# Key tiles of heads 1 to 7 of a graph attention layer: cleared by GpSimd and filled by small transfers, and a new tile order in the first head

### What does this kernel compute?

```python
h = jnp.maximum(_layernorm(x, axis=-1), 0.0)
...
q = (h @ W_q.T).reshape(b, n, H, HD).transpose(0, 2, 1, 3)
k = (h @ W_k.T).reshape(b, n, H, HD).transpose(0, 2, 1, 3)
v = (h @ W_v.T).reshape(b, n, H, HD).transpose(0, 2, 1, 3)
edge_bias = jnp.einsum('bij,h->bhij', edge, W_e[:, 0])
scores = jnp.einsum('bhid,bhjd->bhij', q, k) / math.sqrt(HD) + edge_bias
scores = jnp.where(adj_mask[:, None], scores, -jnp.inf)
attn = jax.nn.softmax(scores, axis=-1)
```

### What was edited?

VectorE makes only the key tile of head 0, in two halves: the first from the copied part of k, the second straight from PSUM, and both ahead of the copy of k's second half. For heads 1 to 7, GpSimd clears the key tile (a memset of the half adjacency tile, after mask, sum and the first part of k are done), and a transfer of 16 rows (32 KB) from SBUF to SBUF brings the head's 16 rows of k. These seven transfers stand on the sync engine's queue ahead of the stores of the parts. In head 0 the row tiles go 0, 2, 1, 3, 4 and so on instead of 0, 1, 2, 3, 4; ScalarE copies row tile 2 before `q_bits(1)` and row tile 3 before `q_bits(2)`, and TensorE makes each low part one row tile later. The mask of tile 7 is made by VectorE after `k_bits(2)` instead of before the first maximum.

```diff
     def max_order(h):
-        return [0, 2, 3, 4, 1, 5, 6, 7] if h else list(range(T))
+        return [0, 2, 3, 4, 1, 5, 6, 7] if h else [0, 2, 1, 3, 4, 5, 6, 7]
...
# sync engine
+            sp.wait_ge(k_part, 1)
+            for h in range(1, H):
+                sp.wait_ge(k_zero, h)
+                sp.dma_start(kh[h][h * HD:(h + 1) * HD, :], parts[h * HD:(h + 1) * HD, 1, 0, :]).then_inc(k_in[h - 1], 16)
             for s in range(2):
                 sp.wait_ge((k_part, q_part)[s == 0], PARTS)
                 sp.dma_start(scratch[s].rearrange("k r n -> r k n"), parts[:, s, :, :]).then_inc(parts_out, 16)
...
# GpSimd
             for g in range(2):
                 norm(2, g)
+            pool.wait_ge(k_part, 1)
+            for h in range(1, H):
+                wait_mask(pool, h)
+                pool.wait_ge(adj_sum, h + 1)
+                nc.gpsimd.memset(adjN[:, h, HALF:N], 0.0).then_inc(k_zero, 1)
             pool.wait_ge(mneg_ready, 2)
...
# ScalarE
-            q_bits(1)
-
             for h in range(H):
                 if h >= 2:
                     wait_fold(act, h - 2, FOLDS - 1)
                 for n, t in enumerate(max_order(h)):
-                    if (h, n) == (0, 3):
-                        q_bits(2)
                     if t >= DIRECT:
                         to_sbuf(folds[:, h % 2, t - DIRECT, :], "max", h, t)
+                    if h == 0 and n in (1, 3):
+                        q_bits(n // 2 + 1)
...
# TensorE
             for h in range(H):
-                pe.wait_ge(k_head, h + 1)
+                if h:
+                    pe.wait_ge(k_in[h - 1], 16)
+                else:
+                    pe.wait_ge(k_head, 2)
                 for n, t in enumerate(max_order(h)):
-                    if (h, n) == (0, 1):
+                    if (h, n) == (0, 2):
                         pe.wait_ge(taken_out, 2)
                         take_out(1, 1)
                         take_out(0, 1)
-                    if (h, n) == (0, 3):
+                    if (h, n) == (0, 4):
                         pe.wait_ge(q_part, 1)
                         take_out(1, 2)
                         take_out(0, 2)
...
# VectorE
+            V.tensor_scalar(kh[0][:, 0:HALF], parts[:, 1, 0, 0:HALF], headm[:, 0:1], None, ALU.mult).then_inc(k_head, 1)
+            u = wait_full(dve, "k", 0)
+            V.tensor_scalar(kh[0][:, HALF:N], u[:, HALF:N], headm[:, 0:1], None, ALU.mult).then_inc(k_head, 1)
             k_bits(0)
 
-            def head_keys(*heads):
-                for h in heads:
...
-                    V.tensor_scalar(kh[h], parts[:, 1, 0, :], headm[:, h:h + 1], None, ALU.mult).then_inc(k_head, 1)
-
-            head_keys(0)
-            mask(7)
...
                 direct_max(h, 1)
                 if h == 0:
                     k_bits(2)
-                    head_keys(1)
                     dve.wait_ge(adj_sum, T)
                     V.reciprocal(re, esum)
-                if h in (1, 2):
-                    head_keys(2 * h + 2, 2 * h + 3)
+                    mask(7)
                 fold(h, 0)
-                if h == 0:
-                    head_keys(2, 3)
```

More of the change, by code:

```diff
@@ L263, in graph_layers @@
         k_head = sem("k_head")
+        k_zero = sem("k_zero")
+        k_in = [sem(f"k_in{h}") for h in range(1, H)]
         stacked = sem("stacked")
```

### What did one profiled run look like?

How to read it: one execution, slowest core, us unless ns; L and a number is a source line. 1 busy time by engine, 2 the same in 40 slices (tenths; PEclk the granted TensorE clock), 3 DMA queues, 4 the chain that set the end, 5 groups by cost and what they waited for, 6 DMA issues and landing times.

```text
span 311.5 us, 4342 instructions; the slowest of 8 cores (307.7 to 311.5 us)
## 1 busy us (share of the span) xinstructions
PE 283.8 (91%) x1582; PEld 156.9 (50%) x1582; DVE 258.6 (83%) x431; ACT 224.4 (72%) x271; POOL 125.1 (40%) x68
## 2 busy tenths in 40 slices
PE   6899999889989899798989998988999999999992
PEld 6355647733434343631111111136643779999992
DVE  1725799887999999999999999977354979999985
ACT  1664748748878888488888888866669766979612
POOL 1591289500000000499998899992670000000000
PEclk9999999999999999999999999999999999999997
DMA  5999700005799000000000000000005300000001
GB/s 158 318 289 342 236 0 0 3 1 202 116 150 138 2 2 2 3 0 2 0 0 3 1 0 3 0 0 0 2 2 142 130 0 2 1 2 0 2 0 67
DMA packets 6872, 18.09 MB, mean 58 GB/s; under 512 B 802, under 2 KB 1346, under 8 KB 6850
## 3 DMA queue, kind: packets, MB, share of 16 engines
q1 hardware_dynamic: 6852, 17.83, 21.7%
HBM read 15.70 MB, written 2.13 MB: 57 GB/s over the span
## 4 chain that ended last, share of the span: by engine, by line
DVE 41%; PE 40%; issue 11%; ACT 3%; DMA 2%; POOL 1%; DVEq 0%; POOLq 0%
PE U L1012 18%; DVE ring L1302 11%; DVE ring L1241 7%; DVE U L1249 6%; PE U L729 5%; DVE adjN L1302 5%; DVE stat L1125 3%; PE U L960 3%; PE U L706 3%; PE U L1008 2%; ACT adjT L623 2%; DMA xin<-x_tiles 2%; POOL stat L425 1%; DVE st L1058 1%; PE U L861 1%
## 5 line engine op out<-in xcount | busy, mean ns | idle before, releaser
L1012 PEld LDWEIGHTS U<-stacks,ring 128*128 128x128 f32 x512 | 57.6, 192 | 1.4 <-issue 1.4
L1012 PE MATMUL U<-stacks,ring 128*128 128x129 f32 x512 | 57.7, 275 | 0.0
L444 POOL TENSOR_SCALAR m<-adjT 128x1024 f32<-128x1024 f32 x8 | 29.1, 3633 | 68.5 <-DVE mneg L1259 67.3
L1302 DVE SCALAR_TENSOR_TENSOR ring<-pm,col,U 128x1024 f32<-128x1024 f32 x44 | 53.0, 1272 | 0.0
L611 ACT ACTIVATE ring<-ring 128x1024 f32<-128x1024 f32 x44 | 46.5, 1057 | 6.5 <-DVE ring L1302 1.2
L500 ACT ACTIVATE ring<-U 128x1024 bf16<-128x1024 f32 x48 | 45.4, 1030 | 7.9 <-DVE mx L1239 5.6
L706 PE MATMUL U<-stacks 97*128 97x512 bf16 x128 | 38.7, 384 | 8.7 <-DVE ring L1302 5.5
L861 PE MATMUL U<-adjN,misc 128*128 128x512 bf16 x128 | 35.9, 379 | 3.8 <-DVE mx L1249 3.0
L729 PE MATMUL U<-adjT,hN 128*128 128x512 f32 x64 | 32.5, 644 | 2.7 <-ACT hN L495 2.7
L706 PEld LDWEIGHTS U<-stacks 97*128 97x128 bf16 x128 | 7.3, 97 | 48.3 <-DVE ring L1302 30.4
L1241 DVE TENSOR_TENSOR ring<-ring 128x1536 bf16<-128x1536 bf16 (+2 forms) x40 | 29.6, 755 | 2.0 <-ACT ring L500 1.4
(11 more groups left out here) (183 smaller groups left out, 458.9 us busy)
## 6 DMA issues: line engine op xcount, KB each, us to landing
adjT<-adj_cols SPq DMA_DIRECT2D x8, 512.0 KB, 11.0
adjN<-adj_rows SPq DMA_DIRECT2D x8, 512.0 KB, 18.7
stacks<-scratch_qk_parts SPq DMA_DIRECT2D x12, 256.0 KB, 11.9
scratch_qk_parts<-misc SPq DMA_DIRECT2D x2, 768.0 KB, 4.9
misc<-scratch_rho SPq DMA_DIRECT2D x3, 512.0 KB, 5.6
late_sb<-late SPq DMA_DIRECT2D x1, 900.0 KB, 21.1
xin<-x_tiles SPq DMA_DIRECT2D x2, 256.0 KB, 6.1
tmpT<-scratch_rho SPq DMA_DIRECT2D x1, 512.0 KB, 7.3
```

Of the source, the lines that this page charges most:

```text
L444: nc.gpsimd.tensor_scalar(m0[:, :], adjT[:, j, :], 0.0, MASKED, ALU.is_equal, ALU.mult).then_inc(m0_ready, 1)
L1012: return pe.matmul(acc_of(h, t), ring[:, j, t * P:(t + 1) * P], vals[:, j, h, :], start=(j == 0 and t in (0, 3, 6)), stop=(j == T - 1), sk ...
L1302: ins = V.scalar_tensor_tensor(score_tile(n), pm[:, bass.ds(sign[h] + (j % 2) * 2 * N, N)], wabs[:, h:h + 1], u[:, :], ALU.mult, ALU.add)
```

### How fast was the old version?

| what | value |
|---|---|
| time, median of 3 runs | 313.13 us (312.32 to 313.62) |
| time of the profiled execution | 313.26 us |
| span of its slowest core (core 1) | 311.5 us; all cores 307.7 to 311.5 us |
| busy over the span | PE 91%, DVE 83%, ACT 72%, POOL 40% |
| chain that ended last | DVE 41%, PE 40%, issue 11%, ACT 3%, DMA 2%, POOL 1% |
| first pass of the attention (core 1) | from 66.6 us to about 128.5 us |

### What was predicted before the run?

VectorE was taken to bound both attention passes; 1.56 us from two pairs of key tiles plus 0.6 us from an earlier start made 2.2 us, so 313.1 - 2.2 = 310.9 us, range 309.6 to 312.8 us.

### Faster or slower?

New time over old: 0.9951, so close to no change.

The changed kernel took 311.18 us (median of 7 runs, 310.69 to 311.45), the kernel before 312.32 us beside it (7 runs, 312.16 to 313.62). The ratio is 0.9951, with a 95% interval of 0.9936 to 0.9966, so 1.1 to 2.0 us less. The profiled execution took 311.45 us, with a span of 309.6 us on its slowest core. In a few executions of these kernels the cores of one die ran at a lower granted clock and the time was over 340 us (one of the five with the cleared key tiles alone was such a one); the ratios leave them out.

What follows compares the result with a forecast made beforehand.

Steps and rivals of the forecast that it cites:

- two pairs of key tiles: Heads 1 and 2, first attention pass: taking a pair off VectorE in each saves 0.78 us a pair, 1.56 us.
- the early start: Head 0: TensorE starts at about 65.8 us instead of 66.50, 0.7 us earlier; about 0.6 us enters the sum.
- Key tiles 1, 2 and 3: Made by VectorE in head 0: they stood in its slack, where TensorE was behind, so removing them gives nothing.
- the run to head 1: TensorE's run, released by k's last low part, which ended at 72.49 us: comes about 0.6 us earlier.
- The one pass from PSUM: Head 0's start: TensorE waits only for a VectorE pass over 512 elements, some 0.69 us after 65.11 us.
- the mask of tile 7: Head 0: the mask moves into the VectorE slack where key tiles 1, 2 and 3 stood; no size given.
- The new tile order: ScalarE enters head 1 a tile ahead, but VectorE sets the pace there, so this adds nothing.
- a head that ends earlier moves everything behind it: VectorE also bounds the second pass, which starts from the last head's maxima, so time saved in heads carries through.
- faster by over 0.5%: Outcome for the whole kernel: a time below 311.56 us, chance 0.66.
- within 0.5%: Outcome for the whole kernel: a time within 0.5% of the kernel before, chance 0.27.
- The way to end slower: Clearings over 4 us each, stores wait some 25 us, stacked loads end after first pass: about 315 us; slower 0.07.

Runs made afterwards that it cites:

- the early start alone: Kernel before with head 0's key tile made in halves, second from PSUM before the copy, and tile 7's mask after k's last low part: 313.71 us, ratio 1.0013.

### Why was the prediction right on the heads, and where it missed?

**The main cause: two pairs of key tiles left VectorE's chain.** The prediction said that VectorE's direct maxima and folds fill heads 1 and 2 without a gap, so that the two key tiles made in each are paid for in full, 0.78 us a pair and 1.56 us in all. Heads 1 and 2 went from 7.28 and 7.26 us to 6.49 and 6.46 us, 1.59 us together. With the clearing and the transfers alone they shrank by the same 1.59 us; with the early start alone they stayed at 7.28 and 7.25 us. Heads 3 to 7 and all behind the second pass kept their lengths and moved forward with them. This is the main cause of the measured gain; the early start below adds 0.63 us.

**Key tiles 1, 2 and 3 cost nothing in head 0.** The prediction put them in VectorE's slack. Head 0 takes 9.43 us with or without them. Its chain runs over VectorE's copies of the low parts of k and then over TensorE's tiles, and none of the parts of the change touches its length.

**The early start was worth what was said, by a narrow path.** The prediction had the key tile of head 0 ready 0.7 us earlier and the run to head 1 0.6 us earlier. The tile was complete 0.64 us earlier after the norm (at 65.95 us instead of 66.50, on cores whose norms began at 55.11 and 55.02 us), the first direct maximum came 0.63 us earlier (11.78 instead of 12.41 us), and all of it reached head 1. The one pass from PSUM was sized at 0.69 us and took 0.75, and 0.34 us for the tile's first half, which the sum does not have, fell in front of it. But the prediction passed over the mask of tile 7 in half a sentence, and the gain hangs on it: with the mask back ahead of the first maximum, all else as changed, that maximum came at 12.49 us and the whole early start was gone. Of these 0.71 us some 0.2 us is an effect of GpSimd's clearings, beside which the mask took 0.91 us instead of 0.69 (an estimate from the two durations).

**The new tile order gave nothing, as predicted, but not for the reason given.** The prediction said that ScalarE enters head 1 a tile ahead and that VectorE sets the pace there. With the order undone the stretch from the third layer norm to the end was 252.30 us against 252.25. ScalarE then copies eight tiles in one run instead of seven after a wait of 1.46 us for TensorE, and both runs end at 79.9 us: ScalarE is not ahead when it turns to head 1.

**What the sum missed inside the cores: 0.2 us.** 1.56 + 0.6 = 2.2 us was forecast. From the third layer norm to the end every core took about 2.02 us less (254.27 to 252.25). The terms measured 0.63 + 1.59 = 2.22 us; the second pass gave back 0.20 us (76.49 to 76.69 us). It falls near the fifth score tile, before which VectorE on one core stands idle for 0.20 us, waiting for nothing that the profile shows:

```profile
126.54 4.86 DVE L1302 SCALAR_TENSOR_TENSOR ring<-pm,col,U 128x1024 f32<-128x1024 f32 x4
...
131.60 4.89 DVE L1302 SCALAR_TENSOR_TENSOR ring<-pm,col,U 128x1024 f32<-128x1024 f32 x4 [0.20 <-issue]
```

All three kernels that hold both the cleared tiles and the early start show it (76.69 to 76.72 us), and neither part alone does (76.50 and 76.48 us). The first eight score tiles take 9.86 us on a core of each of these three, and 9.66 us on a core of each kernel with one part. So the prediction's step that a head that ends earlier moves everything behind it by as much held but for these 0.20 us. What causes them stays open.

**What the time shows of it: a little less.** The forecast was 310.9 us from 313.1, a fall of 2.2 us. The measured ratio of 0.9951 gives about 1.5 us of 312.32 (1.1 to 2.0); 2.02 us would be a ratio of 0.9935, just outside its interval. The time of 311.18 us lies below the 311.56 us that the prediction named for "faster by over 0.5%", but the kernel before took 312.32 us beside it and not 313.13, so the ratio comes out at 0.49% less, on the side of "within 0.5%", which had a chance of 0.27. The changed kernel with the tile order undone, which has the same stretch, measured 0.9916 (0.9886 to 0.9946) beside the kernel before on another chip, which holds 0.9935. And the mean span of the eight cores, 307.3 us over the seven runs after and 309.3 us in the profiled execution before, fell by 2.0 us.

The sum took a stretch saved on every core for a stretch saved in the time, and had no term for the start. The time is that of the slowest of eight cores, and which core that is was decided in both profiled executions before the third layer norm, ahead of anything the change touches. On the eight cores that norm began 51.3 to 55.0 us into the profiled span before, and 51.3 to 55.1 us after, and the slowest core is the one that began it last.

What goes with a late start is a late load of the input. The rows below say how long VectorE waited for it (us in total, times, longest us): the slowest core before, the slowest core after, and the fastest core after.

```profile
DVE st L1058 <- DMA xin<-x_tiles: 6.0, 1, 6.0
```

```profile
DVE st L1070 <- DMA xin<-x_tiles: 6.0, 1, 6.0
```

```profile
DVE st L1070 <- DMA xin<-x_tiles: 4.3, 2, 3.6
```

The clock is not what makes the start late. The rows below are windows of three cores, first the fastest and then the slowest of the changed kernel, and last the slowest of the kernel before: the window, busy time of PE, PEld, DVE, ACT and POOL with instruction counts, granted TensorE clock, DMA share and GB/s.

```profile
8.00:16.00 8.00, 7.23 (x20) 3.13 (x19) 6.34 (x21) 5.75 (x3) 5.63 (x3) 1.00 1.00 325
```

```profile
8.00:16.00 8.00, 7.24 (x10) 3.09 (x11) 6.11 (x23) 5.91 (x7) 4.74 (x4) 0.58 0.97 317
...
PE U L738 <- ACT hN L506: 3.1, 1, 3.1
```

```profile
8.00:16.00 8.00, 7.16 (x11) 3.07 (x12) 6.11 (x23) 5.84 (x7) 4.66 (x4) 1.00 1.00 318
```

On the slowest core after, TensorE waited 3.1 us for the first normalised tile, and its granted clock then stood at 0.50 of full speed, 1.2 GHz, from 8 to 14 us. "TensorE: Matmul & The Clock Gate" in the Trainium skill, under "The HAM clock gate (the "warmup" mystery)", describes such a clock that follows TensorE's activity; the trace agrees, with 0.50 after the wait of 3.1 us and 1.00 on the core without it. But the slowest core before kept 1.00, did about as few matmuls between 8 and 16 us, and began the norm as late, at 55.02 us against 55.11. Why the load comes later on some cores, and whether it makes up the whole difference between their starts, no run here shows. How much of the gap between 2.02 us and the measured 1.5 us is chance of the start is not separated either; the fall of 2.0 us in the mean span speaks for chance.

**The way to end slower did not come.** The prediction's way to a longer time was that GpSimd's clearings are held up by VectorE, take over 4 us each, and make the stores and the stacked loads late. They took 0.52 us each, the stores were issued at 74.1 us instead of 72.1, and the stacked loads were over some 15 us before their first use.

### What carries over to other kernels?

Work that moves off a bounding engine is worth its duration only in the stretches where that engine's chain has no slack: here two of the four places at which key tiles were made paid about 0.8 us each, and the other two paid nothing. Before an operation is said to "start earlier", look at what stands next in the queue of the engine that needs it; here a mask, 0.91 us long beside the clearings, set ahead of the first maximum ate all of 0.63 us. Where the time is a maximum over cores whose starts differ by 4 us, compare the stretch on every core as well, and the mean span over the cores: the stretch agreed between cores to some hundredths of a microsecond, while the interval of the time was 0.9 us wide at its best.

### What did the hardware show that I had not expected?

GpSimd's clearing and VectorE's multiplications from SBUF got in each other's way. With seven clearings beside them the two VectorE operations took 0.72 and 1.09 us instead of 0.49 and 0.69 us, and one clearing took 1.07 us instead of 0.52. With the clearing held back until they were done, all were at their lower values again. The direct maxima, which read PSUM, kept their 1.23 us and the casts of 1024 elements from PSUM their 1.22 us beside the clearings.

"SBUF — State Buffer" in the Trainium skill, under "Who interferes with whom", says that a copy, cast or `tensor_scalar` of VectorE in a two-port mode and any GpSimd operation exclude each other for a whole instruction, whichever starts first. The trace agrees: the mask was longer by 0.40 us, no more than the 0.52 us of one clearing, and a clearing by 0.55 us, no more than the 0.69 us of the mask.

In the changed kernel the clearings cost VectorE nothing in this way, since no such operation stood beside the six first clearings and the seventh came after the mask.
